# Gated cross-attention kernel: key pieces of 128, probability rows padded to 768 columns

**Profiler page.** The page is one execution under the profiler, slowest core; times in us unless marked ns, Lnnn a source line. Parts: engine busy times, 40 slices in busy tenths (PEclk is TensorE's granted clock), DMA queues, the critical chain, the costliest instruction groups (busy, mean ns, idle before and its releaser), DMA issues.

```text
span 1816.1 us, 31801 instructions
## 1 busy us (share of the span) xinstructions
PE 1794.9 (99%) x9720; PEld 1615.8 (89%) x9720; DVE 1330.5 (73%) x2308; ACT 810.9 (45%) x1574; POOL 1184.1 (65%) x900
## 2 busy tenths in 40 slices
PE   7999999999999999999999999999999999999999
PEld 7999999999999878888888888888888888888887
DVE  7888878888888877666666766588766767676657
ACT  6767677677766832323232323243232323232322
POOL 5525445263544679777777777699877777777743
PEclk9999999999999999999999999999999999999999
DMA  5111202021120222111111111123412121212111
GB/s 176 39 41 36 57 22 61 21 62 40 34 69 16 92 97 74 66 54 62 58 58 58 58 58 58 47 66 106 127 57 63 52 69 47 69 46 69 46 47 53
DMA packets 52057, 110.35 MB, mean 61 GB/s; under 512 B 13208, under 2 KB 25496, under 8 KB 52000
## 3 DMA queue, kind: packets, MB, share of 16 engines
q1 hardware_dynamic: 52000, 109.64, 19.3%
HBM read 98.61 MB, written 11.01 MB: 60 GB/s over the span
## 4 chain that ended last, share of the span: by engine, by line
PE 96%; DVE 1%; issue 1%; ACT 1%; DMA 0%; SPq 0%; POOL 0%; ACTq 0%; DVEq 0%
PE bank L781 33%; PE scores L754 28%; PE bank L625 19%; PE scores L696 5%; PE bank L706 4%; PE bank L718 4%; PE bank L632 1%; PE scores L839 0%; DVE h_sum L1051 0%; DMA ctx_raw<-in_ctx 0%; ACT hs L1318 0%; PE bank L754 0%; ACT probs L1190 0%; DVE xs L900 0%; ACT h_full L1317 0%
## 5 line engine op out<-in xcount | busy, mean ns | idle before, releaser
L781 PE MATMUL bank<-w2s,hs 128*128 128x512 f32 x2688 | 620.9, 389 | 1.3 <-DVE xres L1018 1.0
L781 PEld LDWEIGHTS bank<-w2s,hs 128*128 128x128 f32 x2688 | 504.4, 188 | 105.1 <-issue 1.5
L754 PE MATMUL scores<-xs,w1s 128*128 128x448 f32 x2646 | 549.5, 366 | 3.6 <-DVE h_sum L1051 3.5
L754 PEld LDWEIGHTS scores<-xs,w1s 128*128 128x128 f32 x2646 | 495.8, 188 | 48.7 <-DVE h_sum L1051 3.8
L1051 DVE TENSOR_TENSOR h_sum<-scores,h_sum 128x448 f32<-128x448 f32 x441 | 262.7, 619 | 183.3 <-PE scores L754 182.8
L1317 ACT ACTIVATE h_full<-h_sum,b1T 128x448 f32<-128x448 f32 x256 | 170.9, 668 | 303.1 <-DVE h_sum L1051 292.4
L1066 DVE TENSOR_TENSOR acc<-bank,acc 128x512 f32<-128x512 f32 x337 | 229.1, 686 | 71.5 <-PE bank L781 62.9
L900 DVE TENSOR_TENSOR hs<-h_full,hs 128x448 fp32r<-128x448 f32 x256 | 237.9, 930 | 52.2 <-ACT hs L1318 52.1
L1190 ACT ACTIVATE h_sum<-scores 128x448 f32<-128x448 f32 x63 | 34.3, 545 | 475.4 <-PE scores L754 475.4
L1391 POOL TENSOR_SCALAR probs<-probs,row_inv 112x750 f32<-112x750 f32 x60 | 130.6, 2176 | 100.1 <-DVE row_inv L989 100.1
L1493 POOL CAST w1s<-w_stage 128x768 fp32r<-128x768 f32 x64 | 69.0, 1078 | 168.5 <-PE scores L754 168.5
(11 more groups left out here) (128 smaller groups left out, 2197.3 us busy)
## 6 DMA issues: line engine op xcount, KB each, us to landing
w_stage<-in_L_ffn_w SPq DMA_DIRECT2D x128, 512.0 KB, 3.5
ctx_raw<-in_ctx SPq DMA_DIRECT2D x16, 376.0 KB, 3.2
ctx_raw<-in_ctx SPq DMA_DIRECT2D x14, 374.0 KB, 3.2
xa<-in_x SPq DMA_DIRECT2D x16, 224.0 KB, 2.7
xres<-in_x SPq DMA_DIRECT2D x16, 224.0 KB, 2.7
x_scratch<-xres SPq DMA_DIRECT2D x16, 224.0 KB, 2.3
xt_scratch<-yT SPq DMA_DIRECT2D x16, 224.0 KB, 2.8
x_raw<-xt_scratch SPq DMA_DIRECT2D x4, 896.0 KB, 7.7
```

Source lines behind the costliest of these rows:

```text
L754: mm = pe.matmul(product_bank(g, name)[:, 0:TH], w1s[j % 2][:, s, W_OF[name], kc, :], xs[:, i, m, kc, :], start=n == 0, stop=n == 5)
L781: mm = pe.matmul(bank[:, :], hs[j % 2][:, s, ht, t * P:(t + 1) * P], w2s[j % 2][:, m, ht, :], start=n == 0, stop=n == 5)
```

**Timings so far.**

| what | value |
|---|---|
| median of the runs | 1820.34 us (1819.82 to 1822.15) |
| the profiled execution: its span | 1816.1 us |
| TensorE matmuls (PE) busy | 1794.9 us, 99% |
| TensorE weight loads (PEld) busy | 1615.8 us, 89% |
| VectorE (DVE) busy | 1330.5 us, 73% |
| ScalarE (ACT) busy | 810.9 us, 45% |
| GpSimd (POOL) busy | 1184.1 us, 65% |
| chain of work that ended last | PE 96% |

**Computes.**

```python
def _L0_xattn_ref(x, context, Wq, Wk, Wv, Wo, bo):
    q = (x @ Wq).reshape(B, N, HEADS, DIM_HEAD)
    k = (context @ Wk).reshape(B, M, HEADS, DIM_HEAD)
    v = (context @ Wv).reshape(B, M, HEADS, DIM_HEAD)
    sim = jnp.einsum('bihd,bjhd->bhij', q, k) * SCALE
    attn = jax.nn.softmax(sim, axis=-1)
    out = jnp.einsum('bhij,bjhd->bihd', attn, v).reshape(B, N, INNER)
    return out @ Wo + bo
x = x + jnp.tanh(g_xattn[0]) * _L0_xattn_ref(_layernorm(x), ctx_1024, Wq, Wk, Wv, Wo, bo)
x = x + jnp.tanh(g_ffn[0]) * _L0_ffn_ref(_layernorm(x), ...)   # experts, not touched
```

**Change tried.** The piece of keys becomes 128: five pieces of 128 and one of 110 for V and P. The transposes T all take 128 columns, and the probability rows are padded to 768 columns, whose last 18 are set to zero once. The halves become 384 and 366; the scores are laid out so that the border between the halves stays at a PSUM bank's border. C of the next batch waits for the V item that now reads the end of the half.

```diff
-KT = NK // 6
-NKT = NK // KT
-SCORES = slice(512 - 376, 512 - 376 + NK)
-HALVES = [(0, 376), (376, NK)]
-HK = 376
+KT = P
+NKT = -(-NK // KT)
+NKP = NKT * KT
+HK = 384
+SCORES = slice(512 - HK, 512 - HK + NK)
+HALVES = [(0, HK), (HK, NK)]
...
+def keys_of(t):
+    return slice(t * KT, min(t * KT + KT, NK))
+def rows_of(t):
+    return keys_of(t).stop - t * KT
...
-            a("above_keys1", [P, P])
+            a("above_keys1", [P, P + 8])
...
-            probs = a("probs", [P, 4, NK])
+            probs = a("probs", [P, 4, NKP])
...
# V on TensorE
-                    pe.wait_ge(lo_out["C"], number(("C", db, int((t + 1) * KT > HK), 1), b))
-                    keys = slice(t * KT, (t + 1) * KT)
+                    keys = keys_of(t)
+                    pe.wait_ge(lo_out["C"], number(("C", db, int(keys.stop > HK), 1), b))
...
# T on TensorE
+                    if k == 2 and isinstance(b, int) and (b + db, h) == (0, 0):
+                        pe.wait_ge(pads_set, 1)
...
# P on TensorE
-                        v = vst[g][0:KT, kt, hh // 2, 2 * odd:2 * odd + 2, :].rearrange("p s d -> p (s d)")
-                        last = pe.matmul(bank[:, 0:2 * NQ], v, probsT[0:KT, :, kt // 2, (kt % 2) * NQ:(kt % 2 + 1) * NQ],
+                        rows = rows_of(kt)
+                        v = vst[g][0:rows, kt, hh // 2, 2 * odd:2 * odd + 2, :].rearrange("p s d -> p (s d)")
+                        last = pe.matmul(bank[:, 0:2 * NQ], v,
+                                         probsT[0:rows, :, kt // 2, (kt % 2) * NQ:(kt % 2 + 1) * NQ],
...
# exp and scaling write columns 0:NK of the padded rows
-                    act.activation(probs[0:QT, i, :], ps_scores[qt][0:QT, SCORES], ACT.Exp, bias=neg_max[0:QT, i:i + 1],
+                    act.activation(probs[0:QT, i, 0:NK], ps_scores[qt][0:QT, SCORES], ACT.Exp, bias=neg_max[0:QT, i:i + 1],
...
# C of the next batch, GpSimd
-                        pool.wait_ge(in_psum["V"], number(("V", 0, 1, 5 if half else 3), b))
+                        pool.wait_ge(in_psum["V"], number(("V", 0, 1, NKT - 1 if half else HK // KT - 1), b))
...
+                        pool.memset(probs[0:QT, :, NK:NKP], 0.0).then_inc(pads_set, 1)
```

More of the change, by code:

```diff
@@ L329, in flamingo_kernel @@
         max_out, exp_out, inv_out = sem("max_out"), sem("exp_out"), sem("inv_out")
+        pads_set = sem("pads_set")
         probs_scaled = [sem(f"probs_scaled{i}") for i in range(2)]
@@ L680, in make @@
                     _, _, g, t = item
-                    pe.wait_ge(lo_out["C"], number(("C", db, int((t + 1) * KT > HK), 1), b))
-                    keys = slice(t * KT, (t + 1) * KT)
+                    keys = keys_of(t)
+                    pe.wait_ge(lo_out["C"], number(("C", db, int(keys.stop > HK), 1), b))
                     cols = slice(g * G * DH, (g + 1) * G * DH)
-                    last = three(bank[0:KT, 0:G * DH], [([ctxT[:, s, c, keys] for s in range(2)],
+                    last = three(bank[0:rows_of(t), 0:G * DH], [([ctxT[:, s, c, keys] for s in range(2)],
                                                          [wv[:, s, c, cols] for s in range(2)]) for c in range(KC)])
@@ L968, in drain @@
                     _, _, g, t = item
-                    last = sub(vst[g][0:KT, t, :, 1:3, :],
-                               bank[0:KT, 0:G * DH].rearrange("p (a s d) -> p a s d", a=2, s=2),
-                               vst[g][0:KT, t, :, 0::3, :])
+                    rows = rows_of(t)
+                    last = sub(vst[g][0:rows, t, :, 1:3, :],
+                               bank[0:rows, 0:G * DH].rearrange("p (a s d) -> p a s d", a=2, s=2),
+                               vst[g][0:rows, t, :, 0::3, :])
                 elif kind == "T":
@@ L994, in special @@
                         dve.wait_ge(inv_out, number(item, b))
-                        dve.tensor_scalar(probs[0:QT, i, :], probs[0:QT, i, :], row_inv[0:QT, i:i + 1], None,
+                        dve.tensor_scalar(probs[0:QT, i, 0:NK], probs[0:QT, i, 0:NK], row_inv[0:QT, i:i + 1], None,
                                           ALU.mult).then_inc(probs_scaled[qt], 1)
@@ L1198, in hi @@
                     alone(act, passed["act"])
-                    copy(probs[0:QT, i, :], probs[0:QT, i, :],
+                    copy(probs[0:QT, i, 0:NK], probs[0:QT, i, 0:NK],
                          scale=row_inv[0:QT, i:i + 1]).then_inc(probs_scaled[qt], 1)
@@ L1271, in hi @@
                     _, _, g, t = item
-                    last = copy(vst[g][0:KT, t, :, 0::3, :],
-                                bank[0:KT, 0:G * DH].rearrange("p (a s d) -> p a s d", a=2, s=2))
+                    rows = rows_of(t)
+                    last = copy(vst[g][0:rows, t, :, 0::3, :],
+                                bank[0:rows, 0:G * DH].rearrange("p (a s d) -> p a s d", a=2, s=2))
                 elif kind == "T":
@@ L1390, in handle @@
                     alone(pool, passed["pool"])
-                    pool.tensor_scalar(probs[0:QT, i, :], probs[0:QT, i, :], row_inv[0:QT, i:i + 1], None,
+                    pool.tensor_scalar(probs[0:QT, i, 0:NK], probs[0:QT, i, 0:NK], row_inv[0:QT, i:i + 1], None,
                                        ALU.mult).then_inc(probs_scaled[qt], 1)
```

**After the run.** Run time stayed within half a per cent, down by 0.29%.

| | before | after |
|---|---|---|
| median of 11 runs | 1822.15 us (1818.20 to 1827.55) | 1817.43 us (1814.17 to 1819.09) |
| ratio, 95% interval | | 0.9971 (0.996 to 0.9982) |
| profiled execution, span | 1816.1 us | 1815.4 us |
| a middle batch of the attention | 77.75 us | 77.26 us |
| last start of a P group | 637.20 us | 633.60 us |

The kernel is faster by 0.29%, about 5 us. The two profiled spans differ by less, because the experts' part, which the change does not touch, came out between 1173.7 and 1177.8 us in the eight profiles of this study (span less the start of the last batch's projection O). The attention must therefore be compared inside itself.

A forecast was written before the change was run, and what follows sets the result against it. TensorE's matmuls and weight loads were taken as the bound; 14.4 us from the transposes, about three quarters kept, gave 11 us, V even, the rest below 1 us: 1809 us expected, range 1803 to 1819 us.

The forecast's parts named there:

- The load becomes quick at full width: Weight loads of the probability transposes: 128 columns instead of 125 bring 189 ns down towards the 141 ns of xa's transposes.
- The strongest way to the other side: Probability transposes: quick load belongs to xa, not to 128 columns; time 1825 us; slower by over 0.2% had chance 0.08.
- What a transpose saves, 18.8 ns: Probability transposes: 116 ns each falls to xa's 97.5 ns, over 768 transposes 14.4 us.
- A quarter, 3.4 us, is held back for group edges and for waits: Of the transposes' 14.4 us about three quarters, 11 us, kept; blurred group edges and waits for VectorE's and ScalarE's evictions.
- V comes out even: Weight loads of the values: five pieces slightly wider and one narrower, so no net change.
- The price of the other way: If the load stays slow, transposes load three more columns, some 3 ns each, at most 5 us for T and V together.

**Why the prediction was right in its direction and too large in its size.**

The main cause of the measured gain: a weight load of a plain f32 transpose over 112 rows takes 140 ns with 128 columns and 189 ns with 125, and the change gives all 768 transposes of the probabilities 128 columns. With only the transposes widened and everything else of the kernel before kept, the kernel took 1816.57 us against 1823.43 us (ratio 0.9952); with all of the change but transposes of 127 columns it took 1824.35 us against 1823.43 us (0.9994), which can't be told from no change. TensorE is busy for 149.85 of 150 us in a middle stretch of the attention, and with the change each transpose starts 11.7 ns sooner after the one ahead of it.

**The load becomes quick at full width: right.** The prediction took it from the transposes of xa, 141 ns at 128 columns. Transposes of 128 columns that start every 500 bytes load in 141 ns, transposes of 127 columns that start at multiples of 512 bytes in 191 ns. So it is the count of columns, not where the piece starts or which tile it is. The strongest way to the other side, that the quick load belongs to xa alone, is out.

The Trainium skill, in "TensorE: Matmul & The Clock Gate", section "Weight-path perf modes — Fast Weight Load (FWL) and DoubleRow", ties the fast weight load to exactly 128 weights and an input type other than FP32, with no win for fp32. This case's traces agree with the 128. They differ on the type: these transposes are plain f32 and gain 49 ns, and the projections, whose tiles are fp32r, load at 189 to 192 ns in the mean with 128 columns. The measurement decides. It is not the number of rows that separates the two, as the last piece of the values, 110 rows of 128 columns, loads in 188 ns; whether it is the transposing or the type was not tried.

**What a transpose saves, 18.8 ns: wrong, and this is the step that failed.** The prediction divided distances between starts of weight load groups, 0.93 and 0.78 us for eight. Measured, a transpose saves 11.7 ns (9.42 to 8.30 us a batch of 96), 9.0 us over 768 instead of 14.4 us. The trace of the kernel before had this number: by the starts of the matmuls eight transposes of probs took 0.79 us and eight of xa 0.70 us, 11 ns apart. The weight loads of probs began 0.17 us ahead of their matmuls and those of xa 0.10 us ahead, while the group behind either began only 0.02 to 0.03 us ahead, and the distance held that lead; even after the change, with equal loads, the two kinds of group are 0.84 and 0.77 us long by weight loads and both 0.70 us by matmuls. And a saving of 49 ns in the load's duration is 12 ns in the distance: loads of 189 ns followed each other after 99 ns and loads of 140 ns after 87 ns, so they overlap.

**A quarter, 3.4 us, is held back for group edges and for waits: close in size, but by luck.** The quarter was not worked out, and it was taken from too large a sum. The blur of the group edges alone was 5.4 us (14.4 less 9.0); the waits alone were about as large as the whole quarter. The kernels before and after differ by 0.49 us a batch. With GpSimd's scaling, the row maximum and VectorE's half of the transposes' eviction all cut short in both, they differ by 0.89 us. The 0.40 us between are waits that the faster transposes ran into, 3.2 us over eight batches, more than a third of the 9.0 us. Cutting the scaling and the maximum alone gave 0.62 us. So about 0.13 us a batch goes with these two, most likely with GpSimd's scaling of a head whose transposes come right behind it, since 0.09 us of it lies in the transposes that wait for it and in the P group ahead of them. The rest, 0.27 us, is VectorE's eviction, 618 ns for 448 columns, as the products P and one V group wait for it: it went when that was halved. The prediction named VectorE and ScalarE; GpSimd it did not name, and no wait of TensorE for ScalarE appears between 150 and 600 us. ScalarE is on this path all the same, since VectorE's half of the eviction follows ScalarE's (7.8 us of VectorE's idle time there was spent on it in the kernel after); a shorter copy on ScalarE was not tried.

**V comes out even: wrong by about 1 us.** V cost 0.09 us a batch more with the transposes at 127 columns and 0.12 us more in the pair of kernels with the scaling, the maximum and the eviction cut short, where no waits were left: 0.7 to 1.0 us over eight batches. Its loads take 189 ns instead of 186 ns in five pieces and 173 ns in the sixth, but the matmuls do not give the sum back. Why the narrow piece does not make up for the wide ones was not tried. The slope is some 0.9 ns a column between 110 and 128. The Trainium skill, "TensorE: Matmul & The Clock Gate", section "LDWEIGHTS (loading the stationary operand)", has a load take its columns divided by 1.2, in ns. The slope agrees, with 0.83 ns a column by the page; the whole does not, with 107 ns by that formula at 128 columns (an estimate from the page) against the 189 ns measured, and the measurement decides.

**The price of the other way, 3 ns a transpose and at most 5 us: half a misreading.** The rows that it names, 186 and 192 ns, are 6 ns apart for three columns. With transposes of 127 columns, slow loads and the rest of the change, a batch grew by 0.29 us, 2.3 us over eight batches, inside the 5 us.

The sum with measured terms, a batch: 1.09 to 1.12 us for the transposes, less 0.12 us for V and 0.08 us for P, S, K, O and xa beyond their waits, makes the 0.89 us of the pair with scaling, maximum and eviction cut short, which had no waits; less 0.40 us of waits it is 0.49 us, 3.9 us over eight batches. The last P group starts 3.6 us earlier in the profile, and the measured ratio of 0.9971 stands for 5 us (3 to 7 us by its interval). The prediction was 1809 us from a base of 1820 us, a gain of 11 us; the measured time lay inside the range of 1803 to 1819 us, but the gain was less than half of the forecast.

**What to carry to other kernels.**

Give plain f32 transposes exactly 128 columns, padding the source if need be: at 127 nothing is gained. The pieces need not be cut anew for it: with transposes that read 128 columns at the old starts, 125 apart, a batch took 77.12 us, against 77.26 us with the whole change. Price a shorter instruction of a pipelined engine by the distance between matmul starts, beside a group that has a like neighbour ahead, and not by its own duration or by the starts of its weight loads. An engine that shows no waits may be just behind its suppliers: the saving of 1.12 us a batch ran into waits of 0.40 us although TensorE had been busy for 149.85 of 150 us and VectorE for 82%.

**What the runs showed of the hardware.**

The load time has a step, not a slope, at full width for these transposes: 189 ns at 125 columns, 191 ns at 127, 140 to 141 ns at 128. For weight loads of projections there is no step: 173 ns at 110 columns, 186 ns at 125, 189 to 192 ns at 128. Nor do fewer rows make a load of 128 columns quick: 110 rows of values take 188 ns.
